# The closing work of TensorE and POOL written out in each arm in which a loop of unknown length can end

## What was changed

POOL's 16 additions of the closing and TensorE's shared expert for the images 4 to 15 move from behind `tile_loop` into the function `drain`, which `tile_loop` writes into each of its 14 ends. In TensorE's `drain` the two waits are parted: the first two products of the shared expert now come ahead of the wait for `xt_ready`, the next two ahead of the wait for `y_ready`. The functions `late_up` and `late_down` are unchanged.

```diff
@@ POOL
+            def drain(n):
+
+                for b in range(NB):
+                    f = fin_sb[:, b % NFIN, :, :]
+                    pool.wait_ge(S("fin_half"), b + 1)
+                    nc.gpsimd.tensor_tensor(f[:, 0, :], f[:, 0, :], f[:, 1, :], ALU.add).then_inc(S("fin_two"), 1)
             pool.wait_ge(S("tab_ready"), TABLES)
-            tile_loop(pool, scatter_tile, FIRST, lambda n: None)
-
-            for b in range(NB):
-                f = fin_sb[:, b % NFIN, :, :]
-                pool.wait_ge(S("fin_half"), b + 1)
-                nc.gpsimd.tensor_tensor(f[:, 0, :], f[:, 0, :], f[:, 1, :], ALU.add).then_inc(S("fin_two"), 1)
+            tile_loop(pool, scatter_tile, FIRST, drain)
@@ TensorE
-            def drain(n):
-                down(n - 1)
-                pe.wait_ge(S("y_ready"), n)
-                pe.wait_ge(S("xt_ready"), n + 1)
-            tile_loop(pe, tile_step, FIRST, drain)
-
             def late_up(j, m):
...
-            for m in range(4):
-                late_up(1, m)
-            for j in range(1, 4):
-                if j < 3:
-                    late_up(j + 1, 0)
-                    late_up(j + 1, 1)
-                late_down(j)
-                if j < 3:
-                    late_up(j + 1, 2)
-                    late_up(j + 1, 3)
+            def drain(n):
+
+                down(n - 1)
+                late_up(1, 0)
+                late_up(1, 1)
+                pe.wait_ge(S("xt_ready"), n + 1)
+                late_up(1, 2)
+                late_up(1, 3)
+                pe.wait_ge(S("y_ready"), n)
+                for j in range(1, 4):
+                    if j < 3:
+                        late_up(j + 1, 0)
+                        late_up(j + 1, 1)
+                    late_down(j)
+                    if j < 3:
+                        late_up(j + 1, 2)
+                        late_up(j + 1, 3)
+            tile_loop(pe, tile_step, FIRST, drain)
```

## The computation

```python
shared = jax.nn.silu(x @ sg_w.T) * (x @ su_w.T) @ sd_w.T
...
topk_w, topk_i = lax.top_k(masked_scores, K)          # K = 6
topk_w = topk_w / (topk_w.sum(axis=-1, keepdims=True) + 1e-08)
comb = jnp.zeros((T, E), x.dtype).at[jnp.arange(T)[:, None], topk_i].add(topk_w)
h = jax.nn.silu(jnp.einsum('th,eih->eti', x, eg_w)) * jnp.einsum('th,eih->eti', x, eu_w)
routed = jnp.einsum('eti,ehi,te->th', h, ed_w, comb)
return (shared + routed).reshape(B, S, H)
```

## Baseline

| what | value |
| --- | --- |
| time, median of 3 runs | 468.79 us (468.64 to 469.83) |
| profiled execution, its own time | 471.01 us |
| its span in the profile | 469.1 us |
| TensorE (PE) busy | 417.9 us, 89% |
| VectorE (DVE) busy | 303.7 us, 65% |
| ScalarE (ACT) busy | 282.2 us, 60% |
| POOL busy | 247.9 us, 53% |
| POOL's scatters to `y_rows` (line 486) | 114, 984 ns each |
| loads of `y_rows` (line 384) | 16 of 768 KB, 6.8 us from issue to landing |

### One profiled run, no edit

One profiled execution on the slowest core, in us unless ns is written; L12 is line 12 of the kernel. 1 busy time (PEld: TensorE's weight loads), 2 busy tenths in 40 slices (PEclk: granted clock), 3 DMA queues, 4 the chain that ended last, 5 costly groups with the idle time before them and its releaser, 6 DMA issues.

```text
span 469.1 us, 13799 instructions
## 1 busy us (share of the span) xinstructions
PE 417.9 (89%) x4332; PEld 338.6 (72%) x4332; DVE 303.7 (65%) x1071; ACT 282.2 (60%) x708; POOL 247.9 (53%) x283
## 2 busy tenths in 40 slices
PE   1577789999999999978888999999999999987995
PEld 1555567777777777756764899998999999973664
DVE  3764757899989989897985344444444444440987
ACT  4055388788767887757762466676677667751110
POOL 1070000655566666766767756665666666661342
PEclk9979799999999999999999999999999999997999
DMA  8999991122122212238634889677787757744998
GB/s 270 332 352 299 301 298 42 59 70 82 70 70 70 70 70 70 94 108 244 182 104 138 262 256 306 187 240 226 202 247 240 245 161 212 230 137 176 411 384 309
DMA packets 57056, 91.78 MB, mean 196 GB/s; under 512 B 7744, under 2 KB 43714, under 8 KB 56976
## 3 DMA queue, kind: packets, MB, share of 16 engines
q1 hardware_dynamic: 44592, 63.26, 44.9%
q0 software_dynamic: 10080, 25.45, 14.8%
q10 hardware_dynamic: 2304, 2.10, 1.3%
HBM read 84.00 MB, written 40.82 MB: 266 GB/s over the span
## 4 chain that ended last, share of the span: by engine, by line
PE 62%; DVE 15%; ACT 9%; issue 7%; SPq 4%; DMA 2%; ACTq 1%; POOLq 0%; POOL 0%; DVEq 0%
PE ps_low L1279 31%; PE ps L1279 24%; PE ps_low L1336 4%; DVE nmax L822 3%; ACT probt L584 3%; PE ps L1459 2%; ACT kpair L590 2%; SPq L380 1%; SPq L369 1%; SPq L322 1%; ACT qt L597 1%; ACT wring L511 1%; DMA x_sb<-slot_rows 1%; DVE h_all L806 1%; DMA x_sb<-x 1%
## 5 line engine op out<-in xcount | busy, mean ns | idle before, releaser
L486 POOL DMA_INDIRECT y_rows<-x_sb x114 | 112.2, 984 | 63.2 <-issue 49.3
L1279 PE MATMUL ps_low<-probt,vaug 128*128 128x128 f32 x912 | 121.7, 277 | 2.2 <-ACT probt L552 2.2
L1279 PEld LDWEIGHTS ps_low<-probt,vaug 128*128 128x128 f32 x912 | 110.8, 192 | 4.6 <-ACT probt L552 4.0
L545 ACT COPY vaug<-wring 128x512 f32 x115 | 70.9, 616 | 32.1 <-issue 29.0
L1241 DVE TENSOR_TENSOR probt<-probt,ps_low 128x128 f32<-128x128 f32 x100 | 28.8, 288 | 89.4 <-issue 81.9
L1279 PE MATMUL ps<-wring,probt 128*128 x228 | 68.6, 383 | 1.8 <-DVE probt L1021 1.4
L459 POOL DMA_INDIRECT slot_rows<-row,slot_ix x48 | 48.4, 1009 | 16.9 <-issue 16.6
L459 POOL DMA_INDIRECT slot_rows<-xring,slot_ix x48 | 47.2, 983 | 17.7 <-issue 17.4
L425 POOL TENSOR_TENSOR rs<-rv,minus_half 128x2 f32<-128x2 f32 (+1 forms) x20 | 13.1, 657 | 81.2 <-DVE nm L816 81.2
L1009 DVE TENSOR_SCALAR x_sb<-ps,x_sb 128x256 f32<-128x256 f32 x114 | 54.5, 478 | 1.1 <-PE ps L1279 1.0
L822 DVE TENSOR_REDUCE nmax<-ps_low 128x8 f32<-128x1024 f32 x32 | 38.9, 1217 | 17.1 <-PE ps_low L1279 17.1
(11 more groups left out here) (232 smaller groups left out, 735.6 us busy)
## 6 DMA issues: line engine op xcount, KB each, us to landing
wring<-wexp SPq DMA_DIRECT2D x115, 384.0 KB
x_sb<-slot_rows SPq DMA_DIRECT2D x115, 129.0 KB
x_sb<-y_rows SPq DMA_DIRECT2D x16, 768.0 KB, 6.8
slot_rows<-pads SPq DMA_DIRECT2D x1, 8256.0 KB, 34.4
x_sb<-x SPq DMA_DIRECT2D x3, 2048.0 KB, 18.5
slot_rows<-pads SPq DMA_DIRECT2D x5, 516.0 KB, 10.0
x_sb<-x SPq DMA_DIRECT2D x4, 512.0 KB, 5.4
out<-h_all ACTq DMA_DIRECT2D x16, 128.0 KB, 6.5
```

The source lines that it names most:

```text
L486: nc.gpsimd.indirect_dma_start(out=y_dram, out_offset=bass.IndirectOffsetOnAxis(ap=xy[:, q, TO_AT:TO_AT + 1].bitcast(I32), axis=0), in_=xy ...
L545: nc.scalar.copy(wst[:, v % 2, :], wring[:, ds(slots.pop(v), 1), 0:KT * 2 * INTER].rearrange("p a n -> p (a n)")).then_inc(S("wst_ready"), 1)
L1279: return nc.tensor.matmul(*a, **k)
```

## Timing with the edit

Change in run time: +1.3%.

The change makes the kernel slower: 475.58 us (median of 13 runs, 470.67 to 479.55) against 468.67 us before (13 runs, 466.64 to 471.35); ratio 1.0129, 95% interval 1.0102 to 1.0156. The ratios in this document are worked out from fast runs alone (two slow runs of the changed kernel are left out of this one) and are not the quotients of the medians beside them, which here would be 1.0147. The profiled execution took 476.22 us, and its span is 474.4 us against 469.1.

The account below looks back on a forecast made before the run. TensorE was taken to set the pace until the last tile, then the DMA engines' loads, following POOL's last scatter, to bound the closing. Sum: 468.8 - 1.9 - 0.4 + 0.3 = 466.8 us, range 465.2 to 469.0.

Parts of the forecast that it names:

- strongest way to a slower kernel: TensorE's jumps over the written-out closing at tiles 96, 102, 108: about 3.5 us each, 477 us; slower overall given 0.11.
- The expected gain: At POOL's last scatter: idle time shrinks from 2.66 to some 0.8 us, moving loads, landings and additions 1.9 us sooner.
- TensorE's earlier start: At the closing: TensorE gains about 4 us, but VectorE waits for it only 0.52 us, so at most 0.4 us counts.
- The moved jump at the end: After POOL's last addition and TensorE's last product, beside the last stores: the far jump adds perhaps 0.3 us.

## Afterwards

### Why the prediction was wrong

The forecast was 466.8 us, 0.4% faster; it became 475.58, 1.3% slower by the ratio.

**The main cause: jumps over code that never runs.** The prediction held it unlikely that TensorE would stall where it jumps over the closing written into the arms of the tiles 96, 102 and 108, "since the written-out closing is much shorter than the ten turns that the exit jumps over". This is the step that failed: the chance of a slower kernel was set at 0.11 on that reason. TensorE stalled 2.97 us at tile 96 and 1.76 us at tile 108, and behind the longer gap its clock was granted at 0.61 on average for 2.8 us and at 0.59 for 1.5 more, that is at the lower of its two levels for most of it. The stretch from tile 95 to tile 113, which TensorE bounds, grew from 28.36 to 35.13 us. With a copy that never runs in these three arms, and all else as before, the kernel took 477.44 us; with the closing in the arm that runs and the three arms short, 469.39 us against 468.91. So the skipped code makes the loss; the closing in the arm that runs shows none by itself (ratio 1.0001, 0.9973 to 1.0030). In the stretch the two gaps make 4.7 us of it and the lower clock 1.7 us.

What the engine waits for is, by all that the traces show, its instructions. Half of the code in the skipped arms cost nothing that can be measured (469.79 us); twice the code made all three jumps stall, 485.80 us, with gaps of 3.28, 3.55 and 3.13 us, none twice as long as with one copy. In the gap of 2.97 us the trace has one instruction packet of 16 KB, from 389.39 to 390.36 us, and TensorE restarts 1.36 us after it; ahead of the other gap's end one lands at 412.38, and TensorE restarts at 414.02. The same holds for all ten gaps in the four kernels that have them: such a packet lands 1.3 to 1.7 us ahead of each restart. In the kernel before, three such packets fall in the stretch and TensorE waits for none of them; after, there are five. That the gap is this fetch is read from these times and from the cost of half, whole and doubled code; where the code lies within its blocks was not varied by itself. The Trainium skill, "Runtime: NRT & Kernel Launch", section "Instruction fetch mechanics", says the same of such a jump: instructions arrive in blocks of 16 KiB, 256 of them, fetched in sequence, and "a taken branch whose target isn't in the current 2-page window forces a DMA fetch of the target page before execution can continue". As an estimate from these 256 instructions a block, 112 skipped instructions are a little under half a block, and 240 nearly a whole one. The runs fit it: with 112 no idle time at these jumps is above 0.17 us, with 240 it is up to 3.52 us. The same section gives TensorE a store of 2,048 instructions, by which a jump over 240 could have stayed inside; the gaps show that it did not, and the measurement decides.

The prediction had this side as its strongest way to a slower kernel, three stalls of 3.5 us less 2 us of gain, near 477 us. The mechanism was right, but that the sum lies near 475.58 is in part luck: two jumps of the three stalled, for 4.7 us, the clock added 1.7, and the gain of 2 us was not there.

**The expected gain did not exist.** POOL's last scatter was taken to be held by POOL's own jump out of the arms, and 1.9 us were to come from taking that jump away. With the jump gone, POOL still stood idle for 2.66 us ahead of its last scatter, to the hundredth of a microsecond as before. A wait that let VectorE's last count be posted ahead of VectorE's jump did not free the scatter either (470.25 us against 468.91, no difference that can be measured). Two stalls that ended together, TensorE's at 424.64 and POOL's at 424.65, had been read as one cause. They were two: TensorE's went with the jump, POOL's did not, and what holds POOL there is open.

**TensorE's earlier start was worth nothing.** It started 0.5 us after the last `down` began, not 4.8, and its first 24 matrix instructions of the shared expert took 10.46 us instead of 13.60, with a granted clock of 1.00 instead of 0.77. But it then waited 4.96 us for VectorE, which waits for the loads; VectorE's stretch from first addition to last was 34.13 us against 34.27. The prediction had put this off the path and gave it 0.4 us at most; that it is off the path held, and of the 0.4 us no more than these 0.14 came.

**The moved jump at the end** was put at 0.3 us, with no measured row behind it. From VectorE's last operation to the end the profiled execution took 2.3 us longer than before, the one with TensorE's part alone 1.7, and the one with the closing only in the arm that runs no longer. So the jump does not lengthen the end by itself; what goes with it is told in the last section.

### What to carry to other kernels

Code written into an arm that is not taken need not be free: the engine has to jump over it, and where the jump seems to pass what has been fetched it stood still here for 1.1 to 3.6 us, each time, in the stage that the loop bounds. Moving work out of the path of one jump can put it under three others, so count the jumps that the data takes, and keep the skipped arms short: here 112 instructions cost nothing that can be measured and 240 cost 6.8 us over three jumps. And two engines that start again at the same moment need not have waited for the same thing; look at which of them wait for each other before a gain is built on it.

### What was not expected of the hardware

In these traces an instruction fetch seems to delay a kernel's data. An instruction packet of 16 KB goes through one of the 16 DMA engines and takes 0.9 to 1.75 us. The last store is issued at 470.02 us in the kernel after; this is the DMA view from 0.3 us later to the end of the store (busy share of the 16 DMA engines in 40 slices, then queues; q10 carries the stores):

```profile
DMA  8510005999820000000002000000000000000000
...
q10 hardware_dynamic: 203, 0.18, 16.7%
q8 instruction: 1, 0.02, 3.4%
```

Nearly all of the store is through at 471.4 us, but its last nine packets come one by one from 472.88 to 473.5, right behind the instruction packet of 16 KB (471.13 to 472.88). With TensorE's part alone such a packet ends at 470.45, and the store's last packets follow one by one up to 471.47. Before, no such packet falls there, and the store is through 1.4 us after its issue instead of 3.5. With the closing only in the arm that runs the packet came at 465.17, after the store's last one at 464.95, and the end was not longer. The same seems to act at the start of the closing: where TensorE does not jump there, SyncE's first load follows POOL's last scatter by 2.63 us, in three kernels of three, and where it does, by 3.1 to 3.5, with a packet of 16 KB among those of the scatter. Both parts are read from the traces alone; no run tried them by themselves.
